# Strassen's seven products for some of the pairs of a pairwise bilinear layer

**Trace summary.** How to read it: one execution, slowest core, us unless ns; L and a number is a source line. 1 busy time by engine, 2 the same in 40 slices (tenths; PEclk the granted TensorE clock), 3 DMA queues, 4 the chain that set the end, 5 groups by cost and what they waited for, 6 DMA issues and landing times.

```text
span 1333.0 us, 14953 instructions
## 1 busy us (share of the span) xinstructions
PE 1318.4 (99%) x5780; PEld 1087.5 (82%) x5780; DVE 793.1 (59%) x782; ACT 736.4 (55%) x782; POOL 0.2 (0%) x4
## 2 busy tenths in 40 slices
PE   8999999999999999999999999999999999999998
PEld 6888888888888888887878888888888888888887
DVE  4666666566565656554666666665565656565554
ACT  4656655555555555554565656555555555555554
POOL 0000000000000000000000000000000000000000
PEclk8999999999999999999999999999999999999999
DMA  7888777777777776668767888777776777666665
GB/s 245 296 289 277 284 275 263 253 273 263 248 265 251 269 251 237 244 241 320 276 238 283 275 288 282 273 263 268 256 268 246 266 251 273 238 241 245 239 244 222
DMA packets 113014, 349.25 MB, mean 262 GB/s; under 512 B 12080, under 2 KB 12208, under 8 KB 112944
## 3 DMA queue, kind: packets, MB, share of 16 engines
q1 hardware_dynamic: 112944, 348.30, 74.0%
HBM read 96.59 MB, written 251.66 MB: 261 GB/s over the span
## 4 chain that ended last, share of the span: by engine, by line
PE 93%; DMA 2%; DVE 2%; ACT 2%; issue 1%; SPq 0%; DVEq 0%; ACTq 0%
PE sums L184 93%; DMA w_raw<-wt 2%; DVE staged L263 1%; ACT staged L227 1%; DVE x_split L242 1%; ACT w_split L198 0%; ACT x_split L210 0%; SPq L130 0%; SPq L143 0%; SPq L122 0%; SPq L138 0%; SPq L148 0%; DVE w_split L234 0%; DVEq L262 0%; ACTq L206 0%
## 5 line engine op out<-in xcount | busy, mean ns | idle before, releaser
L184 PE MATMUL sums<-x_split,w_split 128*128 128x512 f32 x5760 | 1311.4, 390 | 8.6 <-DVE x_split L242 6.9
L184 PEld LDWEIGHTS sums<-x_split,w_split 128*128 128x128 f32 x5760 | 1082.2, 188 | 237.7 <-issue 12.9
L227 ACT ACTIVATE staged<-staged,biases 128x1024 f32<-128x1024 f32 (+1 forms) x481 | 551.0, 1151 | 555.8 <-DVE staged L263 555.5
L263 DVE TENSOR_TENSOR staged<-sums,fields 128x1024 f32<-128x1024 f32 (+1 forms) x481 | 575.3, 1217 | 75.9 <-PE sums L184 75.3
L234 DVE TENSOR_TENSOR w_split<-w_raw,w_split 128x512 fp32r<-128x512 f32 x240 | 166.3, 693 | 448.9 <-ACT w_split L198 448.9
L198 ACT CAST w_split<-w_raw 128x512 fp32r<-128x512 f32 x240 | 145.6, 607 | 34.2 <-DMA w_raw<-wt 33.6
L242 DVE TENSOR_TENSOR x_split<-fields,x_split 128x1024 fp32r<-128x1024 f32 x60 | 70.9, 1222 | 10.5 <-ACT x_split L210 10.5
L210 ACT CAST x_split<-fields 128x1024 fp32r<-128x1024 f32 x60 | 59.9, 1045 | 2.8 <-DMA fields<-xt 2.8
L170 PE MATMUL sums<-zeros 128*128 128x512 f32 x20 | 7.1, 531 | 1.4 <-DVE zeros L246 1.4
L170 PEld LDWEIGHTS sums<-zeros 128*128 128x128 f32 x20 | 5.3, 273 | 2.8 <-DVE zeros L246 1.4
L198 ACT ACT_TABLE_LOAD x1 | 1.3, 1283 | 0.7 <-PEq L280 0.7
## 6 DMA issues: line engine op xcount, KB each, us to landing
out<-staged SPq DMA_DIRECT2D x479, 512.0 KB, 2.9
w_raw<-wt SPq DMA_DIRECT2D x240, 256.0 KB, 3.8
fields<-xt SPq DMA_DIRECT2D x31, 1024.0 KB, 6.9
fields<-xt SPq DMA_DIRECT2D x2, 512.0 KB, 5.6
out<-staged SPq DMA_DIRECT2D x2, 256.0 KB, 2.8
biases<-bt SPq DMA_DIRECT2D x1, 120.0 KB, 12.3
```

The lines of the kernel that those rows point to most:

```text
L184: mm = pe.matmul(sums[:, o % SLOTS, tile(t)], w_split[:, u.n % WBUFS, w, c, P * m:P * (m + 1)], x_split[:, u.row % 2, x, c, tile(t)], star ...
L227: nc.scalar.activation(staged[:, o % STAGES, cols], staged[:, o % STAGES, cols], ACTF.Identity, bias=biases[:, column:column + 1]).then_in ...
L263: nc.vector.tensor_tensor(staged[:, o % STAGES, cols], sums[:, o % SLOTS, cols], fields[:, u.j, m, cols], ALU.mult).then_inc(multiplied, 1)
```

**Starting point.**

| | before |
|---|---|
| median of 3 runs | 1333.02 us (1332.61 to 1334.53) |
| profiled execution | 1334.79 us |
| its span in the profile | 1333.0 us, mean granted clock 0.997 |
| PE busy | 1318.4 us, 99% of the span, 5780 matmuls |
| DVE busy | 793.1 us, 59% |
| ACT busy | 736.4 us, 55% |
| POOL (GpSimd) busy | 0.2 us, 0% |
| DMA | 349.25 MB, mean 262 GB/s |

**Computes.**

```python
row_idx, col_idx = np.triu_indices(NUM_FIELDS, k=1)
p = emb_inputs[:, row_idx]
q = emb_inputs[:, col_idx]
out = jnp.einsum('bpe,pef->bpf', p, weight) * q + bias
```

**Change tried.** In rows of five pairs and more, pairs are taken two by two in a "turn": one plain pair, with its 24 matmuls for each block, and one pair in Winograd's form of Strassen's scheme. There the 256 x 256 weight is taken as 2 x 2 blocks of 128, the samples as 2 chunks x 2 column tiles, and seven block products of three matmuls each take the place of eight. 47 of the 120 pairs are worked so, in both blocks; the rest, and the first one or two pairs of each row, stay plain. The sums S1 to S4 of weight blocks are made by GpSimd for each such pair, the sums T1 to T4 of sample blocks by DVE for each row; all are split in HI and LO like the operands of before.

PSUM holds two slots of 1024 columns for plain pairs and four banks for the Strassen pairs. One bank is a chain on which PE adds P1, P2, P3 and P4 one after another; P1 is copied by ACT to a second PSUM bank, on which PE adds the other product with A12 for C11. ACT copies two intermediate values of the chain to SBUF, and DVE adds them to the bank of P5 and P7. ACT adds the Strassen pairs' bias, and GpSimd the plain pairs' bias and all LO parts of weights, which DVE made before. The weight buffers go from three to two (two more for Strassen pairs), the output stages from six to three (six further tiles of 512 columns for Strassen pairs), and fields 0 and 1 share one buffer.

The core of the diff (added lines; the lines taken out stand in the kernel above):

```diff
...
+SLOTS = FIELDS - 1
+STAGES = 3
+WARMERS = 20
+PRODUCTS = ((HI, HI), (HI, LO), (LO, HI))
+SHORTEST = 5
+A11, A12, A22, A21 = 0, 1, 2, 3
+PLAIN_BLOCK = ((A11, A12), (A21, A22))
+S1, S2, S3, S4 = 3, 4, 5, 6
+T1, T2, T3, T4 = 0, 1, 2, 3
+R1, C11_BANK, P5_BANK = 0, 2, 3
...
+def periods(row):
+    pairs = FIELDS - 1 - row_field(row)
+    return (pairs - 1) // 2 if pairs >= SHORTEST else 0
...
+            def plain(turn, m, t):
+                u = turn.plain
+                if m == 0 and t == 0:
+                    pe.wait_ge(w_lo_ready, u.n + 1)
+                if t == 0 and u.n > 0:
+                    pe.wait_ge(multiplied, CHUNKS * (u.n - 1) + m + 1)
+                if turn.first and m == 0:
+                    pe.wait_ge(x_lo_ready, TILES * turn.row + t + 1)
+                for c in range(CHUNKS):
+                    for w, x in PRODUCTS:
+                        mm = pe.matmul(sums[:, m, tile(t)], w_plain[:, u.n % 2, w, PLAIN_BLOCK[m][c]],
+                                       x_split[:, turn.row % 2, x, c, tile(t)],
+                                       start=(c == 0 and w == HI and x == HI), stop=(c == CHUNKS - 1 and w == LO))
+                if t == TILES - 1:
+                    mm.then_inc(plain_done, 1)
+            def product(bank, weights, samples, opens, closes, done):
+                for w, x in PRODUCTS:
+                    mm = pe.matmul(parts[:, bank], w_strassen[:, w, weights], samples(x),
+                                   start=(opens and w == HI and x == HI), stop=(closes and w == LO),
+                                   skip_group_check=True)
+                mm.then_inc(done, 1)
+            def t_part(k):
+                return lambda x: t_split[:, x, k]
+            def x_part(row, c, t):
+                return lambda x: x_split[:, row % 2, x, c, tile(t)]
+            def first_product(s, row):
+                pe.wait_ge(a11_lo_ready, s.n + 1)
+                if s.n >= 2:
+                    pe.wait_ge(s_multiplied, 4 * (s.n - 2) + 2)
+                product(R1 + s.n % 2, A11, x_part(row, 0, 0), True, False, chain_done)
...
+            for turn in TURNS:
+                row, s = turn.row, turn.strassen
+                coming = turn.starts()
+                if s is None:
+                    plain(turn, 0, 0)
+                    plain(turn, 0, 1)
+                    plain(turn, 1, 0)
+                    if coming:
+                        first_product(coming, row)
+                    plain(turn, 1, 1)
+                    continue
+                chain = R1 + s.n % 2
+                t_rows = TROWS.index(row)
+                plain(turn, 0, 0)
+                pe.wait_ge(s123_lo_ready, s.n + 1)
+                if turn.period == 0:
+                    pe.wait_ge(t_lo_ready, 4 * t_rows + 1)
+                pe.wait_ge(copied, 3 * s.n + 1)
+                product(chain, S2, t_part(T2), False, False, chain_done)
+                plain(turn, 1, 0)
+                if turn.period == 0:
+                    pe.wait_ge(t_lo_ready, 4 * t_rows + 2)
+                if s.n > 0:
+                    pe.wait_ge(c12_added, s.n)
+                product(P5_BANK, S1, t_part(T1), True, False, side_done)
+                if turn.period == 0:
+                    pe.wait_ge(t_lo_ready, 4 * t_rows + 3)
+                pe.wait_ge(copied, 3 * s.n + 2)
+                product(chain, S3, t_part(T3), False, False, chain_done)
+                plain(turn, 0, 1)
+                pe.wait_ge(a12_lo_ready, s.n + 1)
+                product(C11_BANK, A12, x_part(row, 1, 0), False, True, side_done)
+                if turn.period == 0:
+                    pe.wait_ge(t_lo_ready, 4 * t_rows + 4)
+                pe.wait_ge(copied, 3 * s.n + 3)
+                product(chain, A22, t_part(T4), False, True, chain_done)
+                if coming:
+                    first_product(coming, row)
+                plain(turn, 1, 1)
+                pe.wait_ge(s4_lo_ready, s.n + 1)
+                pe.wait_ge(c22_added, s.n + 1)
+                product(P5_BANK, S4, x_part(row, 1, 1), False, True, side_done)
...
+            def copy_p1(s):
+                act.wait_ge(chain_done, 4 * s.n + 1)
+                if s.n > 0:
+                    act.wait_ge(s_multiplied, 4 * (s.n - 1) + 1)
+                nc.scalar.copy(parts[:, C11_BANK], parts[:, R1 + s.n % 2]).then_inc(copied, 1)
+            def copy_u2(s):
+                act.wait_ge(chain_done, 4 * s.n + 2)
+                if s.n >= 2:
+                    act.wait_ge(c12_stored[s.n % 2], 16 * (s.n // 2))
+                nc.scalar.copy(c12[:, s.n % 2], parts[:, R1 + s.n % 2]).then_inc(copied, 1)
+            def copy_u3(s):
+                act.wait_ge(chain_done, 4 * s.n + 3)
+                if s.n >= 2:
+                    act.wait_ge(c22_stored[s.n % 2], 16 * (s.n // 2))
+                nc.scalar.copy(c22[:, s.n % 2], parts[:, R1 + s.n % 2]).then_inc(copied, 1)
...
+            for turn in TURNS:
+                u, s = turn.plain, turn.strassen
+                coming = turn.starts()
+                if s is None:
+                    if u.n > 0 and u.n + 1 < len(PLAIN):
+                        round_weights(u.n + 1)
+                    if splits_next(turn):
+                        round_row(turn.row + 1, 0)
+                        round_row(turn.row + 1, 1)
+                    if turn is TURNS[PREPARE]:
+                        round_a11(0)
+                        round_s123(0)
+                    if coming:
+                        copy_p1(coming)
+                    if turn.first and periods(turn.row):
+                        round_t(turn.row, T3)
+                        round_t(turn.row, T4)
+                    if next_has_t(turn):
+                        round_t(turn.row + 1, T2)
+                        round_t(turn.row + 1, T1)
+                    continue
+                copy_u2(s)
+                if turn.period > 0:
+                    add_bias(turn.before.strassen, 4, 0, c12[:, (s.n - 1) % 2])
+                if splits_next(turn):
+                    round_row(turn.row + 1, 0)
+                if s.n + 1 < len(STRASSEN):
+                    round_a11(s.n + 1)
+                round_a12(s.n)
+                round_s4(s.n)
+                if next_has_t(turn):
+                    round_t(turn.row + 1, T2)
+                copy_u3(s)
+                if next_has_t(turn):
+                    round_t(turn.row + 1, T1)
+                if splits_next(turn):
+                    round_row(turn.row + 1, 1)
+                if s.n + 1 < len(STRASSEN):
+                    round_s123(s.n + 1)
+                if u.n + 1 < len(PLAIN):
+                    round_weights(u.n + 1)
+                if coming:
+                    copy_p1(coming)
+                add_bias(s, 1, 0, c11[:])
+                add_bias(s, 2, 1, c21[:])
+                add_bias(s, 3, 1, c22[:, s.n % 2])
+                if turn.last:
+                    add_bias(s, 4, 0, c12[:, s.n % 2])
...
+        @block.gpsimd
+        def _(pool):
+            def low_weights(n):
+                pool.wait_ge(w_hi_ready, n + 1)
+                nc.gpsimd.tensor_tensor(w_plain[:, n % 2, LO], w_raw[:, n % 2],
+                                        w_plain[:, n % 2, HI].bitcast(F32), ALU.subtract).then_inc(w_lo_ready, 1)
+            def sum_weights(n):
+                pool.wait_ge(ws_landed[n % 2], 16 * (n // 2 + 1))
+                if n > 0:
+                    pool.wait_ge(s123_lo_ready, n)
+                nc.gpsimd.tensor_tensor(s_raw[:, 0], ws_raw[:, n % 2, A21], ws_raw[:, n % 2, A22], ALU.add
+                                        ).then_inc(s_summed, 1)
+                nc.gpsimd.tensor_tensor(s_raw[:, 2], ws_raw[:, n % 2, A11], ws_raw[:, n % 2, A21], ALU.subtract
+                                        ).then_inc(s_summed, 1)
+                pool.wait_ge(s_summed, 4 * n + 1)
+                nc.gpsimd.tensor_tensor(s_raw[:, 1], s_raw[:, 0], ws_raw[:, n % 2, A11], ALU.subtract
+                                        ).then_inc(s_summed, 1)
+                pool.wait_ge(s_summed, 4 * n + 3)
+                nc.gpsimd.tensor_tensor(ws_raw[:, n % 2, A21], ws_raw[:, n % 2, A12], s_raw[:, 1], ALU.subtract
+                                        ).then_inc(s_summed, 1)
+            def low_a11(n):
+                pool.wait_ge(a11_hi_ready, n + 1)
+                nc.gpsimd.tensor_tensor(w_strassen[:, LO, A11], ws_raw[:, n % 2, A11],
+                                        w_strassen[:, HI, A11].bitcast(F32), ALU.subtract).then_inc(a11_lo_ready, 1)
+            def low_a12(n):
+                pool.wait_ge(a12_hi_ready, n + 1)
+                nc.gpsimd.tensor_tensor(w_strassen[:, LO, A12:A22 + 1], ws_raw[:, n % 2, A12:A22 + 1],
+                                        w_strassen[:, HI, A12:A22 + 1].bitcast(F32), ALU.subtract
+                                        ).then_inc(a12_lo_ready, 1)
+            def low_s4(n):
```

(166 more changed lines are left out.)

343 lines of the change are left out of this document (203 added, 140 removed).

**Effect.** Change in run time: +4.2%.

The changed kernel takes 1389.07 us (median of 4 runs, 1387.27 to 1393.68) against 1333.17 us before: the ratio is 1.0423, interval 1.0397 to 1.0449. It is 4.2% slower, where 1275 us were forecast. The span of the profiled execution is 1385.5 us, at a mean granted clock of 0.994.

What follows compares the result with a forecast made beforehand. The prediction took PE to bound the kernel before and to stay the bound: 1333 - 64 us for 282 fewer matmuls = 1269 us, plus 6 us for waits, gave 1275 us, with a range of 1267 to 1305 us.

Steps and rivals of the forecast that it cites:

- the 64 us: On PE's path: 282 matmuls fewer over both blocks, at 0.227 us each, save 64 us.
- PE bounds the kernel before: Whole kernel before: the chain that ended last is 93% PE, with matmuls busy for 1311.4 us.
- the load of ACT, DVE and GpSimd fits in a turn: Turn of 45 matmuls, 10.2 us: ACT near 6.3 us and DVE near 6.6 fit; GpSimd estimated near 5.9.
- the 5.9 us estimated at DVE's rates: GpSimd in a turn: nine subtractions and sums and two bias passes near 5.9 us, pacing if over 1.7 times slower.
- 6.6: DVE in a turn: two tiles of 1024 at 1.22 us and six of 512 at 0.69, near 6.6 us.
- The step that failed: At row ends, the start and the tail: waits were taken to add 6 us in all.
- the 6 us for all waits at row ends, start and tail: Added for two PSUM slots for plain pairs and no split of the last store: 6 us over the kernel.
- each row adds about 8 us on DVE: DVE per row: four sums and four rests of T, two rests of samples, about 8 us, mostly fitting over two to eight turns.
- The rival: GpSimd or a wait among engines makes turns 12 us, not 10.2: about 1440 us; chance of slower by over 0.2%: 0.12.
- the ring of GpSimd, ACT and DVE: In each turn: a wait among these three engines could take the turn to 12 us instead of 10.2.

**Why the prediction was wrong.**

The main cause: where one row ends and the next begins PE waits for other engines, 60.0 us in all for the rest (LO part) of the weight block A12 from GpSimd and 34.5 us for DVE's multiply of the plain pair's half, counted as what the matmuls' starts are apart over 0.2266 us each. With the turns of the short rows and the end, these waits give back more than the 64 us that the 282 matmuls were worth. With the rest of A12 formed one turn earlier and nothing else changed, the kernel took 1340.57 us for 1389.07.

- That PE bounds the kernel before, and that 282 matmuls less on its path (three for each of 94 Strassen pairs) are worth 64 us: right. In the middle of a long row a turn of 45 matmuls takes 10.18 us, 0.226 us a matmul, and every one of the 282 is saved.
- That the load of ACT, DVE and GpSimd fits in a turn: right in the middle of a row, where the turn holds PE's pace. GpSimd's 11 instructions of such a turn sum to 8.5 us (from its timeline: 1.13 + 0.90 + 3 x 0.47 + 2 x 0.46 + 0.74 + 1.02 + 1.29 + 1.13), not to the 5.9 us estimated at DVE's rates; it had 10.2. DVE's eight sum to 7.5 us there, not 6.6: the two Strassen products whose operands both lie in SBUF take 1.13 and 1.20 us, not 0.69. The Trainium skill, in GPSIMD Engine Reference, section 3.1 (Elementwise — side-by-side cycle accounting), has a GpSimd addition of two tensors 1.96 times as long as DVE's at 2048 elements; this case comes near it, 1.87 times, with 1.29 us for 0.69 us for a subtraction at 512.
- The step that failed: the 6 us for all waits at row ends, start and tail, where the waits grew by 113.8 us and start and tail by 2.6. Behind the 6 us stood two steps. One took GpSimd's load for a turn as the whole question and did not look at what stands in its queue ahead of A12's rest, at the row ends above all: 60.0 us. The other said of the sums and rests of T that each row adds about 8 us on DVE, "spread over two to eight turns, which should mostly fit". They measured 10.6 us (sums and rests of T 167.3 us in 22 rows, rests of samples 90.3 us in 30), and nothing spreads them: the program puts T1 and T2 in a row's last turn and T1's rest, T3 and T4 in the next row's first. There DVE has no room; with the order of this work and of three others changed, it was seen busy for 19 us at a row end but for 0.69 us. With T left out of all rows but the first, the kernel took 1337.67 us, and the two waits together fell from 94.5 to 41.1 us; with A12's rest ahead as well, it took 1312.24 us, so these are two causes that overlap in part.
- The rival was near in kind and off in its form. It had GpSimd, or the ring of GpSimd, ACT and DVE, at 12 us for each turn, and about 1440 us. The turns of a row's middle keep 10.2 us; the loss is 4.6 us in each of 22 rows. GpSimd was not short of time but served PE in the wrong order: its queue held a bias, four sums and a rest, one of them waiting for DVE, in front of the rest of A12. With the load left as it was (1092.2 us busy for 1072.5) and only this order changed, none of the 60.0 us stayed; 17 us of them came back as waits before a plain pair's first half. With the load cut to 48% by moving the bias to ACT, 32.8 us did; there the Strassen weights also came late, behind stores that waited for ACT (302.8 us of GpSimd's waits for 4.7).
- What the forecast did not have at all: GpSimd and DVE lengthen each other. Measured by itself, a GpSimd sum of 128x128 takes 0.47 us, and 0.90 us beside DVE subtractions whose operands both lie in SBUF; those go from 0.69 to 0.93 us. The change put eight such operations for T on DVE at each row end and two products in each of the 94 turns (0.91 and 1.13 us on average), and 11 instructions in each turn on GpSimd, which had none. With GpSimd's Strassen weights left out, the wait for DVE's multiply fell from 34.5 to 22.8 us. A12's rest ahead alone brought it to 29.1. So the hindrance by these weights cost at most 12 us of this wait, and about 6 if what the end of A12's wait gives is taken off. Its cost to the whole kernel was not isolated.
- The new layout has less slack as well: two plain PSUM slots for four and three output stages for six. The turns of the rows without Strassen pairs hold 27.0 us of waits, where the kernel before has 14.6 us in all. Loading fields and weights earlier took 8 us of this away. More slots or stages were not tried, so that the slack is behind the rest is not shown.
- TensorE's clock has little part in the result: of the waits so counted, 5.1 us in the changed kernel and 2.7 us in the kernel before are matmuls at the lower granted clock.

The same arithmetic with the work placed otherwise is worth it: with A12's rest a turn earlier, the plain weights ahead of S1 to S3, T1 and T2 of long rows summed one turn earlier, T4's sum ahead of the first multiply and earlier loads, the kernel took 1311.36 us, 0.9836 of the kernel before (0.9823 to 0.9849).

**What to carry to other kernels.**

Where a change moves work to engines that are half idle, do not stop at load by turn: list, for the turn in which most comes together (the end of a row, of a block), what stands in each engine's queue ahead of the operation the bounding engine needs next, and give that operation its place by its deadline. When a reorder only moves the wait to the next step, the engine has no room there; spread its work into turns that have some.

**What the runs showed of the hardware.**

GpSimd and DVE operations lengthened each other when the DVE operation had two operands in SBUF, and only then: 0.47 us became 0.90 us on GpSimd and 0.69 us became 0.93 us on DVE, and with one DVE operand in PSUM nothing changed (0.46 and 0.68 us). The Trainium skill, in SBUF — State Buffer, section "SBUF: two separate sides", calls it an exclusive lock on a shared pair of ports, taken by a DVE operation with two SBUF inputs against a GpSimd operation that reads SBUF. The run agrees in which operations are hit. It does not agree that the other is blocked for the whole instruction: 24 operations of each took 20.7 us side by side, 0.86 us for a pair, where the same took 14.8 + 10.4 = 25.2 us one after the other.

Matmuls of 512 columns started 0.2266 us apart at the higher granted clock and 0.427 us apart at the lower one. In the traces of the runs named here each fall of the granted clock, but the one at the end, came after a wait of PE. With A12's rest ahead alone 5.9 us were lost at the lower clock; with T1's rest and the sums T4 and T3 also moved ahead of the plain pair's first multiply, where the falls followed waits of 2.3 to 7.5 us, 14.6 us were lost, and 3.1 us in the run of 1311.36 us.
